# Attention strips: subtraction of maxima on GpSimd, scores two iterations ahead, earlier requests for queries, clearing behind the division

## What was changed

GpSimd subtracts the maxima in place of VectorE. Scores and maxima run two iterations ahead, with three buffers of scores in place of two. The request for a strip's queries is made in iteration 3 of the strip two before it, that for its keys in iteration 4 (both were made in iteration 0 of the strip before it). GpSimd's three window copies come one behind each of the first three subtractions of a strip, and the clearing behind the fifth. The carry and the store of the output go to ScalarE.

```diff
@@ -1945,8 +1945,8 @@
         ks = [sb(f"d_ks{i}", [128, 3, WS, PW]) for i in range(2)]
         qw = [sb(f"d_qw{i}", [128, 3, NR, 64]) for i in range(2)]
         vt = [sb(f"d_vt{i}", [128, 2 * C]) for i in range(NV)]
-        sc = [sb(f"d_sc{i}", [128, 2, 3 * 2 * 64]) for i in range(2)]
-        mx = [sb(f"d_mx{i}", [128, 12]) for i in range(2)]
+        sc = [sb(f"d_sc{i}", [128, 2, 3 * 2 * 64]) for i in range(3)]
+        mx = [sb(f"d_mx{i}", [128, 12]) for i in range(3)]
         et = [sb(f"d_et{i}", [128, 2, 3 * 128]) for i in range(2)]
         acc = [sb(f"d_acc{i}", [128, 6, WS, PW]) for i in range(2)]
         rec = sb("d_rec", [128, 3, ON])
@@ -1988,12 +1988,16 @@
 
         @block.sync
         def _(sp):
-            def strips(s):
+            def queries(s):
                 q, r = divmod(s, NR)
                 sl = slice(STEP * PW * r, STEP * PW * r + SN)
                 if s >= 2:
                     sp.wait_ge(windowed, 3 * (s - 1))
                 sp.dma_start(qs[s % 2][:, :, :], rows(qd)[q, :, :, sl]).then_inc(q_loaded[s % 2], 16)
+
+            def keys(s):
+                q, r = divmod(s, NR)
+                sl = slice(STEP * PW * r, STEP * PW * r + SN)
                 if s >= 2:
                     sp.wait_ge(scored, NP * (s - 1))
                 sp.dma_start(ks[s % 2][:, :, :, :].rearrange("p t h w -> p t (h w)"), rows(kd)[q, :, :, sl]).then_inc(k_loaded[s % 2], 16)
@@ -2007,7 +2011,8 @@
                     x = STEP * (2 * i + k)
                     sp.dma_start(vt[n % NV][64 * k:64 * k + 64, :], vd[q, STEP * r:STEP * r + WS, x:x + WS, :]).then_inc(v_loaded[n % NV], 16)
 
-            strips(0)
+            queries(0)
+            keys(0)
             sp.dma_start(bt[:, :, :], biasT).then_inc(par_loaded, 16)
             sp.dma_start(idf[:, :], ident).then_inc(par_loaded, 16)
             sp.dma_start(wp[:, :, :], proj_wT.rearrange("(t p) o -> p t o", p=128)).then_inc(par_loaded, 16)
@@ -2015,21 +2020,25 @@
                 sp.dma_start(bp[:, :], proj_b.rearrange("(t p) -> p t", p=128)).then_inc(par_loaded, 16)
             for n in range(NV):
                 values(n)
+            queries(1)
+            keys(1)
             for n in range(NW):
                 s, i = divmod(n, NP)
-                if i == 0 and s + 1 < NSTR:
-                    strips(s + 1)
+                if i == 3 and s + 2 < NSTR:
+                    queries(s + 2)
+                if i == 4 and s + 2 < NSTR:
+                    keys(s + 2)
                 if n + NV < NW:
                     values(n + NV)
 
         @block.gpsimd
         def _(p):
-            def window(s):
-                p.wait_ge(q_loaded[s % 2], 16 * (s // 2 + 1))
-                if s >= 2:
-                    p.wait_ge(scored, NP * (s - 1))
-                for t in range(3):
-                    p.tensor_copy(qw[s % 2][:, t, :, :].rearrange("p n (h w) -> p n h w", w=WS), windows(qs[s % 2][:, t, :])).then_inc(windowed, 1)
+            def window(s, t):
+                if t == 0:
+                    p.wait_ge(q_loaded[s % 2], 16 * (s // 2 + 1))
+                    if s >= 2:
+                        p.wait_ge(scored, NP * (s - 1))
+                p.tensor_copy(qw[s % 2][:, t, :, :].rearrange("p n (h w) -> p n h w", w=WS), windows(qs[s % 2][:, t, :])).then_inc(windowed, 1)
 
             def clear(s):
 
@@ -2038,29 +2047,21 @@
                 first = 2 if s % NR else 0
                 p.memset(acc[s % 2][:, :, first:, :], 0.0).then_inc(acc_zeroed, 1)
 
-            def carry(s):
-
-                p.wait_ge(laid, 2 * NP * s)
-                p.tensor_copy(acc[s % 2][:, :, 0:2, :], acc[(s - 1) % 2][:, :, STEP:WS, :]).then_inc(acc_ready, 1)
-
-            def store(s):
-                q, r = divmod(s, NR)
-                p.wait_ge(p_evac, 3 * (s + 1))
-                p.dma_start(rows(pout)[q, :, :, ON * r:ON * r + ON], out[s % 2][:, :, :]).then_inc(stored[s % 2], 16)
-
-            window(0)
+            def shift(n):
+                p.wait_ge(max_found, n + 1)
+                by = sc[n % 3][:, :, :].rearrange("p b (m j) -> p (b m) j", j=64)
+                p.tensor_tensor(by, by, mx[n % 3][:, :].rearrange("p (m o) -> p m o", o=1).broadcast_to([128, 12, 64]), ALU.subtract).then_inc(shifted, 1)
+
+            for t in range(3):
+                window(0, t)
             clear(0)
-            for s in range(NSTR):
-                if s + 1 < NSTR:
-                    window(s + 1)
+            for n in range(NW):
+                s, i = divmod(n, NP)
+                shift(n)
+                if s + 1 < NSTR and i < 3:
+                    window(s + 1, i)
+                if s + 1 < NSTR and i == 4:
                     clear(s + 1)
-                if s:
-                    store(s - 1)
-                if (s + 1) % NR:
-                    carry(s + 1)
-            store(NSTR - 1)
-            p.wait_ge(stored[0], 16 * NR)
-            p.wait_ge(stored[1], 16 * NR)
 
         @block.tensor
         def _(pe):
@@ -2090,7 +2091,7 @@
                     pe.wait_ge(et_evac, n)
                 for b in range(2):
                     for t in range(3):
-                        mm = pe.transpose(pT[:, b, 128 * t:128 * t + 128], sc[n % 2][:, b, 128 * t:128 * t + 128], idf[:, :])
+                        mm = pe.transpose(pT[:, b, 128 * t:128 * t + 128], sc[n % 3][:, b, 128 * t:128 * t + 128], idf[:, :])
                 mm.then_inc(turned, 1)
 
             def weigh(n):
@@ -2128,10 +2129,11 @@
                     pe.matmul(pP[hi, 0, 0:ON], wp[:, 2, 0:64], att[:, 2, :], start=False, stop=True).then_inc(projected, 1)
 
             score(0)
+            score(1)
             for n in range(NW):
                 s, i = divmod(n, NP)
-                if n + 1 < NW:
-                    score(n + 1)
+                if n + 2 < NW:
+                    score(n + 2)
                 turn(n)
                 if n:
                     weigh(n - 1)
@@ -2150,13 +2152,24 @@
 
             def expo(n):
                 a.wait_ge(shifted, n + 1)
-                a.activation(sc[n % 2][:, :, :], sc[n % 2][:, :, :], ACT.Exp).then_inc(exp_done, 1)
+                a.activation(sc[n % 3][:, :, :], sc[n % 3][:, :, :], ACT.Exp).then_inc(exp_done, 1)
 
             def turn(n):
                 a.wait_ge(turned, n + 1)
                 if n >= 2:
                     a.wait_ge(summed, n - 1)
                 a.activation(et[n % 2][:, :, :], pT[:, :, 0:384], ACT.Copy).then_inc(et_evac, 1)
+
+            def carry(s):
+
+                a.wait_ge(laid, 2 * NP * s)
+                a.wait_ge(acc_zeroed, s + 1)
+                a.activation(acc[s % 2][:, :, 0:2, :], acc[(s - 1) % 2][:, :, STEP:WS, :], ACT.Copy).then_inc(acc_ready, 1)
+
+            def store(s):
+                q, r = divmod(s, NR)
+                a.wait_ge(p_evac, 3 * (s + 1))
+                a.dma_start(rows(pout)[q, :, :, ON * r:ON * r + ON], out[s % 2][:, :, :]).then_inc(stored[s % 2], 16)
 
             def invert(s):
                 a.wait_ge(laid, 2 * NP * (s + 1))
@@ -2179,16 +2192,22 @@
                 if n + 1 < NW:
                     expo(n + 1)
                 if s and i == 0:
+                    if s % NR:
+                        carry(s)
                     invert(s - 1)
                 if s and i == 3:
                     finish(s - 1, 0)
                     finish(s - 1, 2)
                 if s and i == 4:
                     finish(s - 1, 1)
+                    store(s - 1)
             invert(NSTR - 1)
             finish(NSTR - 1, 0)
             finish(NSTR - 1, 2)
             finish(NSTR - 1, 1)
+            store(NSTR - 1)
+            a.wait_ge(stored[0], 16 * NR)
+            a.wait_ge(stored[1], 16 * NR)
 
         @block.vector
         def _(v):
@@ -2200,16 +2219,14 @@
             v.tensor_copy(wd[hi, hi], wp[hi, 1, 0:64]).then_inc(diag_ready, 1)
 
             def soft(n):
-                o = n % 2
+                o = n % 3
                 v.wait_ge(scored, n + 1)
-                if n >= 2:
-                    v.wait_ge(turned, n - 1)
+                if n >= 3:
+                    v.wait_ge(turned, n - 2)
                 v.tensor_tensor(sc[o][:, :, :], pS[:, :, 0:384], bt[:, :, :], ALU.add).then_inc(biased, 1)
                 v.wait_ge(biased, n + 1)
                 by = sc[o][:, :, :].rearrange("p b (m j) -> p (b m) j", j=64)
                 v.tensor_reduce(mx[o][:, :], by, AX.X, ALU.max).then_inc(max_found, 1)
-                v.wait_ge(max_found, n + 1)
-                v.tensor_tensor(by, by, mx[o][:, :].rearrange("p (m o) -> p m o", o=1).broadcast_to([128, 12, 64]), ALU.subtract).then_inc(shifted, 1)
 
             def lay(n):
                 s, i = divmod(n, NP)
@@ -2232,10 +2249,11 @@
                 v.tensor_tensor(att[:, :, :], acc[s % 2][:, 0:3, 0:STEP, :].rearrange("p t h w -> p t (h w)"), rec[:, :, :], ALU.mult).then_inc(divided, 1)
 
             soft(0)
+            soft(1)
             for n in range(NW):
```

(4 more changed lines are left out.)

## The computation

```python
attn = jnp.einsum('blhic,blhjc->blhij', q, k)
attn = attn + bias[None, None]
e = jnp.exp(attn - jnp.max(attn, axis=-1, keepdims=True))
s = jnp.sum(e, axis=-1, keepdims=True)
s_img = _reverse(s, H, W)
o = jnp.einsum('blhij,blhjc->blhic', e, v)
o_img = _reverse(o, H, W).reshape(B, HEADS, ch, H, W)
out = (o_img / s_img[:, :, None]).reshape(B, C, H, W)
out = _hft(_conv1x1(out, proj_w, proj_b), hft_w, hft_b)
```

## Where the time went without the edit

| what | before |
|---|---|
| median of 3 runs | 5925.23 us |
| the profiled execution | 5926.27 us |
| span of its profile | 5924.5 us |
| busy in the whole span | TensorE 88%, VectorE 69%, ScalarE 48%, GpSimd 14% |
| the strips: start of the first bias addition to start of the last exponential | 2568.8 to 3025.0 us |
| VectorE there: maxima, L2210 (x100) | 95.3 us |
| VectorE there: division, L2232 (x20) | 27.0 us, mean 1348 ns |
| ScalarE there: logarithm and reciprocal, L2165 and L2167 (x20 each) | 22.7 + 22.7 us |
| GpSimd there: window copies, L2032 (x60) | 49.0 us, 95.3 us idle before them, waiting for a DMA |
| GpSimd there: clearing, L2039 (x18 of the smaller form) | 35.3 us, mean 1959 ns |
| GpSimd there: carry, L2044 (x18) | 14.4 us, mean 802 ns |
| queries of one strip, from request to landing | 6.1 us, median of 20 |

### One profiled run, no edit

One profiled execution on the slowest core, in us unless ns is written; L12 is line 12 of the kernel. 1 busy time (PEld: TensorE's weight loads), 2 busy tenths in 40 slices (PEclk: granted clock), 3 DMA queues, 4 the chain that ended last, 5 costly groups with the idle time before them and its releaser, 6 DMA issues. The chain is left out here.

```text
span 5924.5 us, 85814 instructions
## 1 busy us (share of the span) xinstructions
PE 5239.2 (88%) x34678; PEld 2386.9 (40%) x34678; DVE 4114.9 (69%) x4898; ACT 2822.5 (48%) x3955; POOL 806.8 (14%) x826
## 2 busy tenths in 40 slices
PE   7799999999979969978869799989878888888879
PEld 2355555555534424445534333333223333333323
DVE  3477777677611122268878499968879999999963
ACT  1144444444422212234531455526677777867744
POOL 1000000000000001122244100000033333323300
PEclk9899999999989989999989899989989999999999
DMA  6522122121032114344433101013210000000034
GB/s 213 135 38 41 23 40 34 30 41 23 15 106 73 58 49 155 115 138 137 131 123 129 38 21 35 30 41 106 103 40 17 16 28 16 25 28 5 16 111 163
DMA packets 303334, 398.26 MB, mean 67 GB/s; under 512 B 148044, under 2 KB 285764, under 8 KB 299676
## 3 DMA queue, kind: packets, MB, share of 16 engines
q1 hardware_dynamic: 275804, 302.96, 17.3%
q0 software_dynamic: 16096, 73.39, 3.7%
q10 hardware_dynamic: 11040, 16.43, 0.9%
HBM read 226.21 MB, written 166.50 MB: 66 GB/s over the span
## 5 line engine op out<-in xcount | busy, mean ns | idle before, releaser
L3880 DVE TENSOR_TENSOR_SCAN s_h<-s_da,s_h 128x448 f32<-128x448 f32 x672 | 730.1, 1126 | 1.2 <-ACT s_da L3807 1.2
L3727 PE MATMUL s_py<-s_prod,s_idf 128*128 128x448 f32 x1344 | 586.6, 559 | 22.8 <-ACT s_ycol L3820 21.5
L622 PE MATMUL b_pc<-b_ca,b_wdm 128*113 128x392 f32 x1152 | 488.4, 521 | 30.6 <-DVE b_wdm L837 25.4
L3807 ACT ACTIVATE s_da<-s_dt,s_al 128x448 f32<-128x448 f32 x672 | 405.6, 656 | 197.7 <-DVE s_h L3880 147.1
L765 ACT ACTIVATE b_band<-b_psel 124x784 f32<-124x784 f32 x264 | 217.4, 823 | 427.5 <-PE b_psel L690 424.4
L622 PE MATMUL b_pc<-b_cb,b_wdm 128*113 128x392 f32 x960 | 402.4, 519 | 0.0
L3865 DVE TENSOR_TENSOR s_h<-s_dtu,s_pb 128x896 f32<-128x896 f32 x336 | 355.8, 1059 | 30.3 <-POOL s_dtu L3914 22.3
L3887 DVE TENSOR_TENSOR s_prod<-s_h,s_pc 128x896 f32<-128x896 f32 x336 | 361.5, 1076 | 0.1
L3903 POOL TENSOR_TENSOR s_dt<-s_dt,s_dtu 128x448 f32<-128x448 f32 x168 | 249.2, 1483 | 780.6 <-DVE s_h L3880 424.6
L2857 DVE SCALAR_TENSOR_TENSOR j_zc<-j_zt,kept_vec,j_zc 128x896 f32<-128x896 f32 x320 | 344.9, 1145 | 6.8 <-ACT j_zt L2799 6.5
L3727 PEld LDWEIGHTS s_py<-s_prod,s_idf 128*128 128x128 f32 x1344 | 248.7, 192 | 218.0 <-issue 167.2
(11 more groups left out here) (723 smaller groups left out, 11264.3 us busy)
## 6 DMA issues: line engine op xcount, KB each, us to landing
b_qk<-mid_qkvp SPq DMA_DIRECT2D x96, 240.2 KB
d_vt<-mid_vd SPq DMA_DIRECT2D x200, 96.0 KB
d_qs<-mid_qd SPq DMA_DIRECT2D x20, 744.0 KB, 6.1
d_ks<-mid_kd SPq DMA_DIRECT2D x20, 744.0 KB, 7.9
b_v<-mid_qkvp SPq DMA_DIRECT2D x6, 1922.0 KB
mid_pout<-d_out POOLq DMA_DIRECT2D x20, 558.0 KB, 4.7
mid_qkvp<-a_out SPq DMA_DIRECT2D x42, 248.0 KB, 2.1
mid_qkvp<-a_out ACTq DMA_DIRECT2D x42, 248.0 KB, 2.1
```

The source lines that it names most:

```text
L622: mm = pe.matmul(pc[n % 2][0:113, 0:392], wdm[:, slot, p, 0:113], src, start=(w == STARTS[a]), stop=(w + 1 == STARTS[a + 1]))
L3727: mm = pe.matmul(y, idf[:, :], prod[j % 3][:, e, :], start=(pr == 0 and e == 0), stop=False)
L3807: last = a.activation(da[j % 4][:, e, :], dt[s % 2][:, span(c)], ACT.Exp, scale=al[:, u, n:n + 1])
L3880: v.tensor_tensor_scan(x, along(da[j % 4][:, e, :]), x, before_, ALU.mult, ALU.add).then_inc(scanned, 1)
```

## Expected

VectorE at 3.01 us an iteration, TensorE where it projects: 18.4 us a strip plus 1.6 us for its start gives 20.0 us, 2.8 us less, 56 us over 20 strips: 5869 us, range 5825 to 5900 us.

## Measured

The edit hardly moved the run time (-0.3%).

The changed kernel takes 5903.09 us, the median of 7 runs (5898.91 to 5911.05); the kernel before, run beside it, 5918.16 us (5915.02 to 5929.44). That is 15 us less: a ratio of 0.997, with a 95% interval of 0.9961 to 0.998. The profiled execution took 5903.39 us (5926.27 before), its span is 5901.6 us.

The account below looks back on a forecast made before the run.

Parts of the forecast that it names:

- 20.0 us, 2.8 us less than before: Attention strips: a new strip was to take 20.0 us against 22.8 us before, 20 x 2.8 = 56 us in all.
- The sum of 20.0 us: One strip: 3 x 3.05 + 4.94 + 4.27 = 18.4 us, plus about 1.6 us for waits at its start.
- 3.01 us had been worked out: VectorE's need for an iteration after the change: 0.953 + 0.953 + 1.102 us.
- VectorE as the limit: In the strips VectorE sets the pace before the change, with little idle time before its bias addition.
- 99.8 us left VectorE: The subtraction leaves VectorE in the strips: 0.998 us x 100 iterations.
- TensorE limits the projecting iterations: TensorE becomes the limit where it projects: 4.94 us with the first half, 4.27 us with the second.
- the estimated 2.0 us: GpSimd's time for a subtraction of 768 elements; with about 14.5 us a strip GpSimd is not the limit.
- The way to a slower kernel: GpSimd's subtraction, sharing SBUF with VectorE, takes 4 us; GpSimd needs 24.6 us a strip, kernel near 5960 us; slower: 0.07.
- The 1.6 us for a strip's start: Added to each strip for what the new order still makes wait at its start.
- one of its two causes: At a strip's start: ScalarE's carry, logarithm and reciprocal in one piece; queries requested only about 6 us before GpSimd wants them.

## Review

### Why the prediction was wrong

The forecast was 5869 us, 56 us less than before. The kernel became faster, but by 15 us.

- **The main cause.** The forecast took a strip at 20.0 us, worked out from the lengths of the work, and subtracted it from the 22.8 us that a strip took before. The new strip takes 21.74 us. About once a strip TensorE stands still for want of instructions, while 744 KB of keys and 558 KB of output are being moved; what that costs was in the measured figure of before and was left out of the sum for after. With the keys of the first two strips used again in all later ones, the changed kernel took 5870.9 us, and TensorE's idle time without a wait fell from 53.7 to 16 us; with a load of the same 744 KB put back that no engine waits for, it took 5900.7 us, and that idle time was back at 50 us. So about 32 us of the 41 us that are missing are this. About half of it is not the standing itself: behind the stops TensorE is granted the lower clock, and from the first to the last maxima the same multiplications kept it busy for 365.3 us at a mean granted clock of 0.92, and for 349.2 us at 0.97 without the later keys.
- **The step that failed** is "20.0 us, 2.8 us less than before": it compares a new strip without these stops with an old one that has them. Without the loads of queries and keys a strip takes 21.26 us in the kernel before and 20.07 us in the changed one (20.0 us had been worked out): the change is worth 1.2 us a strip, not 2.8 us, and 17 us in all without these loads, 15 us with them. The trace of the kernel before could have told it: TensorE's waits there held 37 us with no cause, a term that the forecast put at nothing in the new strip. The sum of 20.0 us itself held without the loads (it takes 3.05 us for an iteration without a projection where 3.01 us had been worked out, 0.1 us a strip).
- **A smaller term left out.** The maxima run two iterations ahead, so more is left to do behind the last of them: from their last start to the last transposition's start it takes 9.0 us in place of 3.5 us. That gives 5.5 us back once. With the 33 us that the strips won less than forecast this makes 39 of the 41 us; where the other 2 us lie is open.
- **VectorE as the limit: right, and why so little came of it.** 99.8 us left VectorE, as said. 80 us of it became VectorE's idle time for TensorE. That TensorE limits the projecting iterations was forecast at 4.94 and 4.27 us and measured at 4.94 and 4.26 us.
- **GpSimd: right, with the size on the careful side.** The subtraction took 1.473 us in place of the estimated 2.0 us. The way to a slower kernel, 4 us for a subtraction, did not come.
- **The 1.6 us for a strip's start: the size about right, one of its two causes wrong.** GpSimd's wait for the queries (91.1 us in all) costs nothing: without the loads of queries too, the kernel took 5874.4 us as against 5870.9 us without those of keys alone. TensorE's wait for the exponential is 8.4 us in the changed kernel and 33.9 us, 1.7 us a strip as against the 1.6 us added, when the keys are left out, nearly all in a strip's second and third iteration; that ScalarE's carry, logarithm and reciprocal cause it was argued, not tried.

### What to carry to other kernels

Before a forecast subtracts a worked-out time from a measured one, both must hold the same disturbances: idle time without a cause in the old profile is to be expected in the new one too, unless the change removes its reason. In this kernel, where TensorE runs 236 instructions in an iteration of some 4 us, large loads and stores that fall together delay its instructions; there it pays to spread them. Requesting the keys one iteration later, behind the store of the output, alone gave the changed kernel another 16 us (ratio 0.9943 as against 0.997), about as much as the change itself had brought.

### What the hardware showed that was not expected

Large transfers of data delay TensorE's instructions. These come in packets of 16.4 KB, about one for each iteration of 118 multiplications with their weight loads; in the stretch of 5.8 us in which 1.42 MB of keys, values and output moved, none started, and TensorE stopped in the middle of a group, to go on 1.3 us after the end of the next packet. All 30 such stops of over 0.25 us in the stage, 53.4 us in all, ended 1.23 to 1.59 us after the end of such a packet. Behind a stop of 3.39 us the granted clock was 0.50, the lower of its two levels (1.2 GHz), and six transpositions took 1.54 us in place of 0.88 us. The same 744 KB in three parts an iteration apart left 30 us of such idle time in place of 54 us.

The Trainium skill, page "Runtime: NRT & Kernel Launch", section "Instruction fetch mechanics", says that instructions come in blocks of 16 KiB, 256 to a block, and that the cost of crossing a block is mostly hidden. The trace agrees on the size (4.51 MB in 275 packets) and shows that the cost is not hidden here: 53.7 us without a wait in a stage of 430 us. The Trainium skill, page "DMA: Bandwidth & Descriptors", section "Queues, rings and completion order", says that a DMA engine takes turns between its queues a whole packet at a time; that a block of instructions waits its turn behind packets of a large load would fit the runs, but none of them shows the turns themselves, and why the blocks come late stays open.
